# Delta branch statistics inside the delta rule, gate weights requested one stage earlier, dispatch inputs ahead of the folding

### What is the reference?

```python
local_short = _fir(v_direct, firs)
local_long = _fir(v_direct, firl)
stats = concatenate([_stats(t) for t in (local_short, local_long, delta_out, v_direct)], -1)
# _stats(x): mean, variance, mean of |x| and L2 norm over the 32 features of a head
gin = concatenate([hs_exp, stats], -1)
logits = gelu(gin @ gW1 + gb1) @ gW2 + gb2          # gate over the four branches
...
logits = einsum('tzd,ed->tze', x, phi_w) + phi_b    # dispatch: 2048 slots
```

### Which lines change?

In the delta rule, three groups of 8 batches of `delta` (24 in all) are reduced at steps 12, 14 and 16 after the group's first batch number, and squared by ACT at step 13 after it. The branch-statistics stage handles the last 8 batches of `delta` alone. Its SP queue issues the gate's 20 loads ahead of the four mask loads and the four of xw, and POOL clears `gate_w1_stats` there; the tiles and their two semaphores now belong to the enclosing scope. In dispatch, PE's first transpose stands ahead of the four folding matmuls, and ACT's first two inputs and first transposed copies ahead of the four folding copies.

```diff
 def delta_rule
+        dsquares = m.sb("delta_squares_a", [128, GB, D])
+        dsq_done, dsq_used = m.sem("delta_sq_done"), m.sem("delta_sq_used")
+
+        def delta_group(s, offset):
+            n, r = divmod(s - offset, GB)
+            return n if r == 0 and 0 <= n < B // GB - 1 else None
...
 (ACT, end of step)
+                    n = delta_group(s, 13)
+                    if n is not None:
+                        act.wait_ge(taken, GB * n + GB + 1)
+                        if n:
+                            act.wait_ge(dsq_used, n)
+                        act.activation(dsquares[:, :, :], g.delta[:, GB * n:GB * n + GB, :], ACT.Square).then_inc(dsq_done, 1)
...
 (DVE, end of step)
+                    for offset in (12, 14, 16):
+                        n = delta_group(s, offset)
+                        if n is not None:
+                            c = slice(GB * NH * n, GB * NH * n + GB * NH)
+                            heads = g.delta[:, GB * n:GB * n + GB, :].rearrange("p b (h d) -> p b h d", d=DH)
...
+                            if offset == 12:
+                                dve.wait_ge(taken, GB * n + GB + 1)
+                                dve.tensor_reduce(by_head(g.s1[:, 2, c]), heads, AX.X, ALU.add)
+                            elif offset == 14:
+                                dve.tensor_reduce(by_head(kinds[:, c, 2, 2]), heads, AX.X, ALU.add, apply_absolute_value=True)
+                            else:
+                                dve.wait_ge(dsq_done, n + 1)
+                                dve.tensor_reduce(by_head(g.s2[:, 2, c]), dsquares[...], AX.X, ALU.add).then_inc(dsq_used, 1)
 def branch_statistics
-        sq = m.sb("branch_squares", [128, B, D])
+        sq = m.sb("branch_squares", [128, GB, D])
-        heads = g.delta[:, :, :].rearrange("p b (h d) -> p b h d", d=DH)
+        heads = g.delta[:, last, :].rearrange("p b (h d) -> p b h d", d=DH)
+            @block.gpsimd
+            def _(pool):
+                pool.memset(g.w1s[:, :, :], 0.0).then_inc(zero, 1)
+
             @block.sync
             def _(sp):
+                for to, src in ((g.small[:, 0:4], io.gb2), (g.small[:, 4:20], io.log_temp), (g.small[:, 20:36], io.floor),
+                                (g.small[:, 36:40], io.conv_res)):
+                    sp.dma_start(to, src.partition_broadcast(128)).then_inc(g.gw_in, 16)
+                sp.dma_start(g.w1[:, :], io.gw1[0:D, :]).then_inc(g.gw_in, 16)
+                sp.dma_start(g.w2[:, :], io.gw2).then_inc(g.gw_in, 16)
+                sp.dma_start(g.b1[:, :], io.gb1).then_inc(g.gw_in, 16)
+                sp.wait_ge(zero, 1)
+                for u in range(2):
+                    for h in range(NH):
+                        sp.dma_start(g.w1s[64 * u + 16 * h:64 * u + 16 * h + 16, h, :], io.gw1[D:D + 16, :]).then_inc(g.gw_in, 16)
+                sp.dma_start(g.wo[:, :], io.wo).then_inc(g.wo_in, 16)
+                for h in range(NH):
+                    sp.dma_start(g.onw[h * DH:(h + 1) * DH, :], io.o_norm_w).then_inc(g.wo_in, 16)
                 for n in range(4):
                     r = slice(8 * n, 8 * n + 8)
                     sp.dma_start(g.mask[:, r, :], io.mask[r].rearrange("b q k -> q b k")).then_inc(g.mask_in, 16)
...
-                act.activation(sq[:, :, :], g.delta[:, :, :], ACT.Square).then_inc(sq_done, 1)
+                act.activation(sq[:, :, :], g.delta[:, last, :], ACT.Square).then_inc(sq_done, 1)
...
 (the three reductions write s1[:, a, c], kinds[:, c, a, 2], s2[:, a, c] in place of [:, a, :] and so on)
 def gate_mix_project: the loads and the memset above are removed from it
...
 def dispatch
 (PE)
-                pe.wait_ge(w_in, 32)
-                for q in range(QC):
-                    c = slice(512 * q, 512 * q + 512)
-                    if q >= 2:
-                        pe.wait_ge(phi_out, q - 1)
-                    pe.matmul(p_l[q % 2][:, :], g.phimap, raw[:, c], start=True, stop=True).then_inc(phi_mm, 1)
...
                 inputs(0, 0)
+                pe.wait_ge(w_in, 32)
+                for q in range(QC):
+                    (the same four matmuls)
                 turns(pe, turn)
...
 (ACT)
-                for q in range(QC):
-                    act.wait_ge(phi_mm, q + 1)
-                    act.activation(g.phi[0:D - 1, 512 * q:512 * q + 512], p_l[q % 2][0:D - 1, :], ACT.Copy).then_inc(phi_out, 1)
-                act.wait_ge(phi_out, QC)
-                act.sem_inc(lg_done, 2)
                 act.wait_ge(setup, 4)
                 act.wait_ge(shift_done, 1)
...
                 inputs(0, 0)
                 inputs(1, 1)
                 transposed(0, 0)
+                for q in range(QC):
+                    (the same four copies, the wait and the sem_inc)
                 turns(act, turn)
```

More of the change, by code:

```diff
@@ L774, in step @@
                                               AX.X, ALU.add).then_inc(sq_used, 1)
+                    for offset in (12, 14, 16):
[3 more added lines that the diff above has]
+                            heads = g.delta[:, GB * n:GB * n + GB, :].rearrange("p b (h d) -> p b h d", d=DH)
+                            by_head = lambda t: t.rearrange("p (b h) -> p b h", h=NH)
+                            if offset == 12:
[5 more added lines that the diff above has]
+                                dve.wait_ge(dsq_done, n + 1)
+                                dve.tensor_reduce(by_head(g.s2[:, 2, c]), dsquares[:, :, :].rearrange("p b (h d) -> p b h d", d=DH),
+                                                  AX.X, ALU.add).then_inc(dsq_used, 1)
                 for s in range(B + R):
@@ L783, in branch_statistics @@
     with Memory(nc) as m:
-        sq = m.sb("branch_squares", [128, B, D])
+        GB = 8
+        last = slice(B - GB, B)
+        c = slice((B - GB) * NH, B * NH)
+        sq = m.sb("branch_squares", [128, GB, D])
+        zero = m.sem("gate_zero")
         s1, s2 = g.s1, g.s2
         sq_done, dve6, sum_done, l2_done = m.sem("br_sq_done"), m.sem("dve6"), m.sem("br_sum_done"), m.sem("l2_done")
-        heads = g.delta[:, :, :].rearrange("p b (h d) -> p b h d", d=DH)
+        heads = g.delta[:, last, :].rearrange("p b (h d) -> p b h d", d=DH)
         kinds = g.stats[:, :, :, :].rearrange("p b h (a k) -> p (b h) a k", k=4)
         with nc.Block() as block:
+            @block.gpsimd
+            def _(pool):
+                pool.memset(g.w1s[:, :, :], 0.0).then_inc(zero, 1)
             @block.sync
             def _(sp):
+                for to, src in ((g.small[:, 0:4], io.gb2), (g.small[:, 4:20], io.log_temp), (g.small[:, 20:36], io.floor),
[11 more added lines that the diff above has]
+                    sp.dma_start(g.onw[h * DH:(h + 1) * DH, :], io.o_norm_w).then_inc(g.wo_in, 16)
                 for n in range(4):
@@ L808, in _ @@
                 a = 2
-                step.mark(dve.tensor_reduce(s1[:, a, :].rearrange("p (b h) -> p b h", h=NH), heads, AX.X, ALU.add))
-                step.mark(dve.tensor_reduce(kinds[:, :, a, 2].rearrange("p (b h) -> p b h", h=NH), heads, AX.X,
+                step.mark(dve.tensor_reduce(s1[:, a, c].rearrange("p (b h) -> p b h", h=NH), heads, AX.X, ALU.add))
+                step.mark(dve.tensor_reduce(kinds[:, c, a, 2].rearrange("p (b h) -> p b h", h=NH), heads, AX.X,
                                             ALU.add, apply_absolute_value=True))
                 dve.wait_ge(sq_done, 1)
-                step.mark(dve.tensor_reduce(s2[:, a, :].rearrange("p (b h) -> p b h", h=NH),
+                step.mark(dve.tensor_reduce(s2[:, a, c].rearrange("p (b h) -> p b h", h=NH),
                                             sq[:, :, :].rearrange("p b (h d) -> p b h d", d=DH), AX.X, ALU.add))
@@ L852, in gate_mix_project @@
         hid = m.sb("gate_hidden", [128, 4, NH * S])
[L853 to L857, removed]
+        w1, w1s, w2, b1, small, wo, onw = g.w1, g.w1s, g.w2, g.b1, g.small, g.wo, g.onw
         left = m.sb("gate_rest", [128, NH])
@@ L862, in gate_mix_project @@
         ot = m.sb("o_t", [128, 2, 2 * S])
-        wo, onw = m.sb("wo", [128, D]), m.sb("o_norm_w", [128, 1])
         p_s = m.ps("p_stats")
@@ L868, in gate_mix_project @@
         p_o = m.ps("p_projected")
-        w_in, wo_in, wo_done, zero, small_done = (m.sem(n) for n in ("gw_in", "wo_in", "wo_done", "gate_zero", "small_done"))
+        wo_done, small_done = m.sem("wo_done"), m.sem("small_done")
         stt_mm, stt_done, hid_mm, hid_done, lg_mm = (m.sem(n) for n in ("stt_mm", "stt_done", "hid_mm", "hid_done", "lg_mm"))
@@ L882, in _ @@
             def _(sp):
[L883 to L894, removed]
                 sp.wait_ge(hid_mm, P)
@@ L898, in _ @@
                     sp.dma_start(g.hst[:, r, :], io.ctx[r].rearrange("b k d -> k b d")).then_inc(g.ctx_in, 16)
-            @block.gpsimd
-            def _(pool):
-                pool.memset(w1s[:, :, :], 0.0).then_inc(zero, 1)
             @block.tensor
@@ L956, in _ @@
                 transpose(0)
```

(21 more changed lines are left out.)

### What does the profiler show before the change?

How to read it: one execution, slowest core, us unless ns; L and a number is a source line. 1 busy time by engine, 2 the same in 40 slices (tenths; PEclk the granted TensorE clock), 3 DMA queues, 4 the chain that set the end, 5 groups by cost and what they waited for, 6 DMA issues and landing times. The chain is left out here.

```text
span 1423.4 us, 28392 instructions
## 1 busy us (share of the span) xinstructions
PE 1163.4 (82%) x9292; PEld 693.5 (49%) x9292; DVE 1024.6 (72%) x1697; ACT 714.9 (50%) x2161; POOL 361.8 (25%) x404
## 2 busy tenths in 40 slices
PE   3996738577719966999999967888888779999998
PEld 2663413255516753555555532333333245666667
DVE  4443449577755794777777749999999667777776
ACT  1334427344433533888888846666666233323320
POOL 0222310473000000000000007888888700000000
PEclk9997559655559965999999989999999989999999
DMA  3000259322120020000000050000000000000000
GB/s 100 0 0 8 35 170 339 132 55 51 42 73 1 1 60 1 1 0 0 0 0 0 0 178 0 0 1 0 0 0 0 0 1 0 9 8 7 7 13 17
DMA packets 66779, 46.73 MB, mean 33 GB/s; under 512 B 38177, under 2 KB 61857, under 8 KB 66209
## 3 DMA queue, kind: packets, MB, share of 16 engines
q1 hardware_dynamic: 61490, 40.35, 9.8%
q10 hardware_dynamic: 5088, 3.55, 0.8%
q0 software_dynamic: 144, 2.10, 0.3%
HBM read 35.49 MB, written 6.29 MB: 29 GB/s over the span
## 5 line engine op out<-in xcount | busy, mean ns | idle before, releaser
L1359 ACT ACTIVATE exp_scores<-p_score,neg_score_max 128x128 f32<-128x128 f32 x512 | 182.8, 387 | 10.2 <-DVE neg_score_max L1412 10.2
L1865 ACT ACTIVATE exp_t<-p_comb 128x512 f32<-128x512 f32 x128 | 76.5, 597 | 166.4 <-PE p_comb L1824 166.4
L1596 PE MATMUL p_slots_in<-logits,x_slots_in 128*128 128x512 f32 x256 | 134.1, 615 | 29.5 <-ACT x_slots_in L1661 22.5
L1833 PEld LDWEIGHTS p_y<-slots_out,exp_t 128*128 128x128 f32 x1024 | 130.8, 192 | 38.3 <-issue 30.9
L1588 PE MATMUL p_logit<-phi_t,x_slots_in_t 128*128 128x512 f32 x256 | 134.1, 613 | 1.3 <-ACT logits L1642 0.8
L1822 PE MATMUL p_comb<-x_t,phi_t 128*128 (+1 forms) x256 | 131.1, 594 | 2.2 <-POOL slot_sel L1812 2.2
L1833 PE MATMUL p_y<-slots_out,exp_t 128*128 128x128 f32 x1024 | 131.2, 275 | 0.0
L1547 POOL TENSOR_TENSOR logits<-logits,slot_max 128x2048 f32<-128x2048 f32 x32 | 116.5, 3641 | 52.5 <-DVE neg_expert_max L1685 28.4
L1685 DVE TENSOR_REDUCE neg_expert_max<-logits 128x32 f32<-128x2048 f32 x32 | 119.1, 3722 | 0.0
L1557 POOL TENSOR_TENSOR logits<-logits,dispatch_sums 128x2048 f32<-128x2048 f32 x32 | 116.5, 3643 | 0.0
L1359 ACT ACTIVATION_READ_ACCUMULATOR exp_scores<-p_score,neg_score_max 128x1 f32 x512 | 116.1, 227 | 0.0
(11 more groups left out here) (250 smaller groups left out, 2237.1 us busy)
## 6 DMA issues: line engine op xcount, KB each, us to landing
toeplitz<-in_fir_taps SPq DMA_DIRECT2D x16, 1024.0 KB, 10.4
kt_qt_b<-qkv SPq DMA_DIRECT2D x32, 128.0 KB, 2.0
expert_w<-in_expert_w SPq DMA_DIRECT2D x1, 4096.0 KB, 16.3
x_res<-in_x SPq DMA_DIRECT2D x4, 512.0 KB, 11.2
scratch_blocks<-diag_blocks SPq DMA_DIRECT2D x32, 64.0 KB, 1.8
low<-scratch_blocks SPq DMA_DIRECT2D x1, 2048.0 KB, 7.8
scratch_inv<-inv POOLq DMA_DIRECT2D x1, 2048.0 KB, 6.7
inv_blocks<-scratch_inv SPq DMA_DIRECT2D x128, 16.0 KB, 1.7
```

The costliest lines, as they stand in the source:

```text
L1359: ins = act.activation(e[:, u, h, :], p_s[k][:, j * S:(j + 1) * S], ACT.Exp, bias=nmx[:, u, h:h + 1], accum_out=sm[:, u, h:h + 1])
L1596: mm = pe.matmul(p_x[q][:, :], xs[:, (v - USE) % 2, :], lg[:, (v - USE) % NL, 512 * q:512 * q + 512], start=False, stop=True, skip_group_c ...
L1833: mm = pe.matmul(p_y[u][:, j * D:(j + 1) * D], ec[:, u, k, j * S:(j + 1) * S], g.yt[:, k, :], start=k == 0 and j == 0, stop=k == ET - 1, s ...
```

### How long did it take before?

| what | us |
|---|---|
| time, median of 3 runs (lowest, highest) | 1425.39 (1424.4, 1426.01) |
| profiled execution: own time / span of its trace | 1425.58 / 1423.4 |
| busy: PE / DVE / ACT / POOL | 1163.4 / 1024.6 / 714.9 / 361.8 |
| delta rule: two z in a row, in its middle | 341.31, 345.05 |
| delta rule: first z, last copy of `delta` | 271.07, 398.22 |
| branch statistics: first instruction, last one | 399.29, 415.44 (0.60 long) |
| gate stage: first instruction | 416.96 |
| cross attention: first instruction | 549.03 |
| dispatch: first instruction | 832.75 |
| granted TensorE clock over the span | 0.876 |

### What was expected?

Three places, each bound by something else: a 3.74 us engine loop in the delta rule, SP's issuing at the barrier, PE's wait for gate weights. +1.5 - 0.1 - 7.7 - 1.4 = -7.7 us, so 1417.7 us, range 1414 to 1421.

### Faster or slower?

The edit saved 0.79% of the run time.

The changed kernel took 1415.41 us (median of 6 runs, 1412.13 to 1417.63) against 1425.70 us for the kernel before (6 runs, 1424.21 to 1430.63). The ratio is 0.9921 with a 95% interval of 0.9901 to 0.9941: faster by 10.3 us, by 8.4 to 14.1 us within the interval. The profiled execution took 1412.13 us, 3.3 us under its own median.

What follows compares the result with a forecast made beforehand.

Steps and rivals of the forecast that it cites:

- the shorter reductions: Branch statistics: 9.6 us off DVE buys only 0.1 us, since SP's 16.6 us of issuing ends last at the barrier.
- 7.7 us for the weights: Gate stage: first hidden matmuls no longer wait 7.75 us for weights; whole stage comes 7.7 us earlier.
- PE's start: Gate stage: with the weights landed, PE starts at about 417.4 instead of 425.2.
- ACT's three table loads: Gate stage: three loads of 1.28 us from 417.0, done at 421.3, before the hidden sums at 422.
- the cost in the delta rule: Delta rule: nine steps get a second reduction, z comes 0.15 to 0.25 us late in each, 1.5 us lost.
- the strongest way to the other side: Delta rule: no slack, nine reductions cost 10.9 us against 9.2 won, time 1427.1 us; slower given 0.02.
- The three squares on ScalarE: Delta rule: the three ACT squares fall into ACT's waits.
- Dispatch: Dispatch start: two inputs, the transpose and its copies, done in the wait for phi, give 1.4 us.

### Why the time fell by 10 us and not by 8

**The main cause.** Before, two stretches followed one another: DVE reduced `delta` of 32 batches three times (13.2 us), then, behind the barrier, SyncE's queue issued the gate's loads while PE stood idle 7.75 us for them. After, PE starts its first hidden matmuls 17.6 us behind the first instruction of the branch statistics, where it needed 25.9. The saving of 8.3 us there, and a little over 1 us at the start of dispatch, is what the traces show of the 10.3 us. It is bounded by the issuing: 28 loads take SyncE 16.5 us in a row (396.82 to 413.29). With those of the mask and of the cross-attention weights issued from ScalarE's queue instead, the same program took 1410.8 us against 1415.4, and the gate stage started 12.4 us behind the statistics' start, not 17.3.

**The parts don't add up, as forecast.** The forecast said that the shorter reductions buy almost nothing, because SyncE becomes the last engine at the barrier with 7.4 + 9.2 = 16.6 us of issuing. That held: DVE ended 9.3 us ahead of SyncE, the stage became 0.36 us shorter (forecast 0.1), and with only the weights requested early the kernel took 1417.5 us. What the forecast did not say is that it works the other way too: with only the statistics moved it took 1416.4 us. Either part alone brings 9 to 10 us by the medians, where both and dispatch bring 10.3. The traces say it more sharply: counted from the statistics' first instruction, the first Gelu comes 8.9 us sooner with the statistics alone, 7.6 us with the weights alone and 8.2 us with both. With the statistics alone the same loads are issued in one run of SyncE, with only a barrier in the middle, and PE starts 16.5 us behind the first of them. So once the statistics have moved, asking for the weights a stage earlier gains nothing by these traces, one execution of each kernel: their 9.2 us of issuing only change sides of the barrier. The "7.7 us for the weights" is thus not the weights' own share, but what either part saves.

**The weights' wait.** The forecast took 7.7 us off for it; the way from the gate stage's first instruction to the first Gelu became 7.80 us shorter. The forecast clocked PE's start at 0.4 us behind the gate's first instruction and ACT's three table loads ahead of the hidden sums; both came so (414.40 against 414.13; tables in by 418.47, Gelu at 419.29). The page DMA: Bandwidth & Descriptors of the Trainium skill, section "Rules for kernel authors", has the general rule: issue the load early, compute, wait late. The trace agrees: the wait of 7.75 us is gone.

**The step that failed: the cost in the delta rule.** The forecast took the 3.74 us of a step as a loop that goes through z, found 0.96 us of idle time ahead of z for 1.13 us of extra work, and charged 0.15 to 0.25 us to each of nine steps, 1.5 us in all. The runs showed 0.03 us: 123.84 us from first z to last before, 123.87 after. z does come 0.08 us late, but what the loop goes through is the masking, and that is released by PE's outputs about 0.35 to 0.43 us behind z. The mistake was to read the idle time before one DVE instruction as the slack of the step; the masking's release was a second one, and the masking's own spacing (3.74 us with or without the extra work) shows it. The rows give the slack: z starts 2.17 us behind the one reduction (342.88 to 345.05), which holds DVE for 1.13 us before the next instruction can start, so 1.04 us are free there (and not 0.96, which is counted from the end of a row of 1.21 us); the masking starts 0.43 us behind z where 0.19 us is enough, 0.24 us more. Of these 1.28 us the extra reduction takes 1.13. A further one in the same steps would by this estimate cost 2.26 - 1.28 = 0.98 us a step. It was tried: it cost 0.97 us in each step that masks, with the masking 0.19 us behind z, and 8.6 us over the delta rule. Without any slack the change would have paid the 10.9 us that the forecast named as the strongest way to the other side; with 1.28 us a step it paid nothing. The three squares on ScalarE, forecast to fall into its waits, are in the same 123.87 us.

**Dispatch.** Forecast 1.4 us; 1.40 us are gone between the folding's last copy and the first logits (gap 1.59 before, 0.19 after). In the profiled execution 1.15 us reach the first logits, since the eight folding matmuls took 5.97 us instead of 5.23; their granted clock was 0.59 of full speed there (828 to 832 us) and 0.69 before (839 to 843 us). With dispatch alone changed, 1.5 us reach it. What is left of that for the program is less sure than the forecast had it. With dispatch alone changed the last 24 matmuls of the stage took 12.18 us at a granted clock of 0.86, before 10.87 us at 1.00, and from dispatch's first instruction to the experts' it was 305.3 us in both; the times of that kernel (ratio 0.9988, interval 0.9974 to 1.0002) don't show a gain either. In three of the four traced kernels with the new order these matmuls took 12.2 us, in the kernel after 10.87; in the three with the old order they took 10.87 us each. So the new order may bring the lower clock there; no run was made to tell. From dispatch's first instruction to the experts' the new order has 304.0 to 305.3 us and the old 305.3 to 307.0.

**The sum.** Leaving out the 1.5 us that weren't lost, the forecast's terms give 9.2 us; the traces give 9.3 us; the medians gave 10.3 us, with an interval from 8.4 us. The 4.2 us by which the two profiled executions differ in code that both share are for the most part luck: the profiled execution of the kernel after was the fastest of its six, 3.3 us under their median, and the one before 0.1 us under its own. Over the seven kernels traced here the first z comes at 268.6 to 271.1 us, from the first Gelu to dispatch it takes 401.8 to 403.8 us, and from the first slot_max to the end 572.0 to 574.5 us; the kernel after lies at or near the quick end of each. The time fell by 2.6 us more than forecast (10.3 against 7.7): 1.5 us that weren't lost, 0.1 us by which the other terms were short of the traces, and 1 us that no trace assigns and that lies within the interval. No run was made to tell whether any of that comes with the change.

### What carries over to other kernels?

- Before work is moved off an engine in a stage that ends in a barrier, add up each engine's time there, the issuing queue's too. Two changes that shorten different engines of one serial path can share one gain, as here; test them apart before crediting either.
- Idle time before one instruction is not the slack of a pipelined step. Look for the instruction whose spacing stays constant when its neighbours move, and for what releases it; here that was the masking, released by PE.
- Where a queue's issuing is the last at a barrier, give some of its loads to another engine's queue that is idle there: 4.6 us here, by the medians of two sets of runs.

### What did the runs show of the hardware that wasn't expected?

One load takes little of its queue, but a row of them does: from one small load to the next it is about 0.47 us on SyncE's queue (0.43 us of it issuing), and about 1 us for a mask load of 512 KB, while the gate's small loads land 1.7 to 3.1 us after their issue. The landings overlap, the issuing doesn't. The page DMA: Bandwidth & Descriptors of the Trainium skill, section "Issuing engines are not separate DMA queues", says that issuing on several engines saves only the sequencer's time to start them, which it calls usually small against the transfer. Load by load the trace agrees, 0.43 against 1.7 to 3.1 us; but it was just that time which the split over two queues saved, and 28 loads in a row, four of them the mask's, put 16.5 us of it in the path.

The first load of cross-attention weights, right behind the four mask loads, took 1.74 us to issue (2.01 before), the three of the same size behind it 0.43 us each. What it waited for is not shown.

ACT's issuing is hardly dearer than SyncE's: 0.45 us for a cross-attention weight (0.43 on SyncE), and four mask loads in 4.6 us (4.0 on SyncE) while both queues were at work. The landings are another matter: with the mask's loads on ACT's queue, eight small loads of gate weights that SyncE issued at the same time landed 5.6 us after their issue (median), and 1.7 us when the mask came behind them on one queue. Here they were still in time for PE.
